# Causal attention as one run of 384 steps, with the score mask on GpSimd and packed row-max units, and a final norm in 16 pieces

## What was changed

- The attention's halves are no longer separate turns: 384 steps run on without a break, and values are multiplied two steps after their scores instead of one.
- Score tiles on the diagonal get no mask matmul. Their 128 diagonal columns are a matmul of their own over 128 operand rows, of which 16 new ones hold a coarse mask in blocks of 8 keys, and GpSimd clears what lies above the diagonal after exp (one affine_select of 4 heads x 128 in each diagonal step).
- A row-max unit of 128 keys holds 4 heads and one of 256 keys 2 heads, in one PSUM bank and one reduce: 38 units in a group instead of 48. Units are spread evenly over the steps and run 19 steps ahead of their scores, so that 60 units come before the first step, not 96.
- The residual is loaded and x3 stored in two pieces a sequence.
- The final norm works on 16 pieces of 512 rows, six loads ahead, in place, with 4 rows next to each other on a partition; loads and stores are issued by one queue.
- Semaphore increments that nothing waits for (ticks) are gone from all stages.

```diff
-                sp.sem_inc(ticks.sem, 1)
...
-    MAX_UNITS = [[(hd, t, kc) for hd in range(g * G, g * G + G) for t in range(NT) for kc in range(1 + (t >= 4))]
-                 for g in range(2)]
-    NM = len(MAX_UNITS[0])
-    def ring_uses(more):
-        steps, n = [], 0
-        for k in range(NS + 2):
-            gaps = [[] for _ in range(5)]
-            if more:
-                for gap in range(MAX_COUNTS[k]):
-                    gaps[gap].append(("max", n))
-                    n += 1
-            if k == 1:
-                gaps[0].insert(0, ("guard", 0, 1))
-            if k == 14 and more:
-                gaps[0].insert(0, ("guard", 1, 0))
-            if k >= 2 and STEPS[k - 2][2] == 4 * STEPS[k - 2][1] + 3:
-                gaps[2].insert(0, ("out", STEPS[k - 2][0] * 2 + STEPS[k - 2][1]))
-            steps.append(gaps)
-        return steps
-    MAX_COUNTS = [4] * (NS - 2) + [2] * 4
-    RING_USES = [ring_uses(more) for more in (False, True)]
-    PROLOGUE_ORDER = [("max", n) for n in range(2 * NM)]
-    PROLOGUE_ORDER.insert(NM + 1, ("guard", 1, 0))
-    ORDER = [[use for gaps in steps for gap in gaps for use in gap] for steps in RING_USES]
-    PROLOGUE_USES, USES = len(PROLOGUE_ORDER), len(ORDER[1])
-    assert USES % 3 == 0
...
+    HALVES = 2 * N
+    K_STEPS = HALVES * NS
+    GROUP_STEPS = NS // 2
+    GROUPS = 2 * HALVES
+    UNITS = [(h0, (4, 2, 1, 1)[t % 4 if kc or t < 4 else 3], t, kc) for h0 in range(G) for t in range(NT)
+             for kc in range(1 + (t >= 4)) if h0 % (4, 2, 1, 1)[t % 4 if kc or t < 4 else 3] == 0]
+    NM = len(UNITS)
+    SLOTS = 4 * GROUP_STEPS
+    UNIT_AT = {u * SLOTS // NM: u for u in range(NM)}
+    assert len(UNIT_AT) == NM
+    LEAD = 7
+    LAST = K_STEPS + 10
+    def step_of(k):
+        return STEPS[k % NS]
+    def is_diagonal(k):
+        g, c, j = step_of(k)
+        return j >= 4 * c
+    def output_of(k):
+        if not 0 <= k < K_STEPS:
+            return None
+        g, c, j = step_of(k)
+        return k // NS * 4 + g * 2 + c if j == 4 * c + 3 else None
+    def ring_uses(k):
+        gaps = [[] for _ in range(4)]
+        n = k + LEAD + GROUP_STEPS
+        if n // GROUP_STEPS < GROUPS:
+            for gap in range(4):
+                slot = n % GROUP_STEPS * 4 + gap
+                if slot in UNIT_AT:
+                    gaps[gap].append(("max", n // GROUP_STEPS, UNIT_AT[slot]))
+        if (k + LEAD) % GROUP_STEPS == 0 and 0 < (k + LEAD) // GROUP_STEPS < GROUPS:
+            gaps[1].insert(0, ("guard", (k + LEAD) // GROUP_STEPS))
+        if output_of(k - 3) is not None:
+            gaps[2].insert(0, ("out", output_of(k - 3)))
+        return gaps
+    AHEAD = [use for k in range(-LEAD - GROUP_STEPS, 0) for gap in ring_uses(k) for use in gap]
+    AHEAD.insert(NM + 2, ("guard", 0))
+    RING = {use: at for at, use in enumerate(
+        AHEAD + [use for k in range(LAST) for gap in ring_uses(k) for use in gap])}
+    DIAGONAL = {k: n for n, k in enumerate(k for k in range(K_STEPS) if is_diagonal(k))}
...
+            load_operands(0)
+            sp.wait_ge(aug_in[0][0].sem, aug_in[0][0].at(0, 11))
+            load_operands(1)
+            sp.wait_ge(aug_in[1][0].sem, aug_in[1][0].at(0, 11))
+            load_values(0)
+            load_operands(2)
+            guard_rows(0)
+            load_operands(3)
+            load_values(1)
+            for c in range(2):
+                load_residual(0, c)
+            for k in range(LAST):
+                i, in_sequence = k // (2 * NS), k % (2 * NS)
+                if k and k % GROUP_STEPS == 0 and k // GROUP_STEPS + 3 < GROUPS:
+                    sp.wait_ge(s_ready.sem, s_ready.at(k - 1, 1))
+                    load_operands(k // GROUP_STEPS + 3)
+                if (k + LEAD) % GROUP_STEPS == 0 and (k + LEAD) // GROUP_STEPS < GROUPS:
+                    guard_rows((k + LEAD) // GROUP_STEPS)
+                if k > NS and k % NS == 2 and k // NS + 1 < HALVES:
+                    sp.wait_ge(av_done.sem, av_done.at(k - 3))
+                    load_values(k // NS + 1)
+                for c in range(2):
+                    if k >= 43 + 8 * c and (k - 43 - 8 * c) % (2 * NS) == 0 and (k - 43 - 8 * c) // (2 * NS) + 1 < N:
+                        i = (k - 43 - 8 * c) // (2 * NS)
+                        sp.wait_ge(h3_added.sem, h3_added.at(8 * i + 6 + c))
+                        load_residual(i + 1, c)
+                    if k >= 49 + 8 * c and (k - 49 - 8 * c) % (2 * NS) == 0 and (k - 49 - 8 * c) // (2 * NS) < N:
+                        i = (k - 49 - 8 * c) // (2 * NS)
+                        sp.wait_ge(x3_done.sem, x3_done.at(2 * i + c))
+                        sp.dma_start(tiles_of(x3, i, c), x3s[:, 4 * c:4 * c + 4, :]).then_inc(x3_out[c].sem, 16)
...
+            def bank_of(use):
+                at = RING[use]
+                if at >= 3:
+                    pe.wait_ge(ring_read.sem, ring_read.at(at - 3))
+                return ring_bank[at % 3]
+            def row_max(group, u):
+                h, g = group // 2, group % 2
+                q, k = aug["q"][h % 2], aug["k"][h % 2]
+                if u == 0:
+                    pe.wait_ge(aug_in[g][h % 2].sem, aug_in[g][h % 2].at(h // 2, 11))
+                    if group < 2:
+                        pe.wait_ge(rows_set.sem, rows_set.at(group))
+                    elif group == 2:
+                        pe.wait_ge(rows_set_2.sem, rows_set_2.at(0))
+                h0, heads, t, kc = UNITS[u]
                 n_keys = min(512, P * (t + 1) - 512 * kc)
                 diagonal = n_keys == P * (t + 1) - 512 * kc
-                bank = ring_bank[at % 3]
-                pe.wait_ge(ring_read.sem, ring_read.at(i, at - 3))
-                mm = pe.matmul(bank[:, 0:n_keys], q[0:SCORE_ROWS, hd, t * P:t * P + P],
-                               k[0:SCORE_ROWS, hd, 512 * kc:512 * kc + n_keys], start=True, stop=not diagonal)
-                if diagonal:
-                    mm = pe.matmul(bank[:, n_keys - P:n_keys], eye_b[:, :], mask[:, 0, :], start=False, stop=True)
+                bank = bank_of(("max", group, u))
+                if n_keys == P:
+                    pe.matmul(bank[:, 0:heads * P], eye_b[:, :], mask[:, 0:heads, :], start=True, stop=False)
+                for n in range(heads):
+                    hd = g * G + h0 + n
+                    own = bank[:, n * n_keys:n * n_keys + n_keys]
+                    mm = pe.matmul(own, q[0:SCORE_ROWS, hd, t * P:t * P + P],
+                                   k[0:SCORE_ROWS, hd, 512 * kc:512 * kc + n_keys], start=n_keys > P,
+                                   stop=not diagonal or n_keys == P and n == heads - 1)
+                    if diagonal and n_keys > P:
...
+                        mm = pe.matmul(own[:, n_keys - P:n_keys], eye_b[:, :], mask[:, 0, :], start=False, stop=True)
                 mm.then_inc(ring_ready.sem, 1)
...
+            def scores(k, head):
+                g, c, j = step_of(k)
+                h = k // NS
                 lo, n = width(c, j)
                 pair, hh = head // 2, head % 2
                 hd = g * G + head
-                diagonal = j >= 4 * c
-                if k % 12 == 0 and head == 0:
-                    pe.wait_ge(guard_in[g].sem, guard_in[g].at(i, half))
-                bank = s_bank[pair]
-                if hh == 0:
-                    pe.wait_ge(exp_done.sem, exp_done.at(i, (half * NS + k - 1) * 2 + pair))
-                mm = pe.matmul(bank[:, hh, 0:n], aug["k"][half][0:ROWS, hd, j * P:j * P + P],
-                               aug["q"][half][0:ROWS, hd, lo:lo + n], start=True, stop=not diagonal)
-                if diagonal:
-                    mm = pe.matmul(bank[:, hh, 0:P], eye_b[:, :], mask[:, 1, :], start=False, stop=True)
+                if k % GROUP_STEPS == 0 and head == 0:
+                    pe.wait_ge(guard_in[g].sem, guard_in[g].at(h))
+                if hh == 0 and k >= 1:
+                    pe.wait_ge(exp_done.sem, exp_done.at(k - 1, pair))
+                keys, queries = aug["k"][h % 2][:, hd, j * P:j * P + P], aug["q"][h % 2][:, hd, lo:lo + n]
+                past = 0
+                if is_diagonal(k):
+                    past = P
+                    mm = pe.matmul(s_bank[pair][:, hh, 0:P], keys, queries[:, 0:P], start=True, stop=True)
+                if past < n:
+                    mm = pe.matmul(s_bank[pair][:, hh, past:n], keys[0:ROWS], queries[0:ROWS, past:n], start=True,
+                                   stop=True)
                 if hh == 1:
...
-            def values(i, half, k):
-                g, c, j = STEPS[k]
+            def values(k):
+                g, c, j = step_of(k)
+                h = k // NS
                 lo, n = width(c, j)
-                if k == 0:
-                    pe.wait_ge(v_in.sem, v_in.at(i, half))
-                pe.wait_ge(exp_done.sem, exp_done.at(i, (half * NS + k) * 2 + 1))
-                if j == 0:
```

(172 more changed lines are left out.)

382 lines of the change are left out of this document (105 added, 277 removed).

## The computation

```python
def _L1_attn_ref(x, W_kqv, m):            # x: 8 x 1024 x 256, 16 heads of 16
    k, q, v = jnp.split(x @ W_kqv, 3, axis=-1)
    ...
    rel = (jnp.arange(S)[None, :] - jnp.arange(S)[:, None]).astype(x.dtype)
    bias = m[None, :, :, :] * rel[None, None, :, :]
    score = jnp.einsum('bqhd,bkhd->bhqk', q, k) / scale + bias
    score = jnp.where(causal[None, None, :, :], score, -jnp.inf)
    attn = jax.nn.softmax(score, axis=-1)
    return jnp.einsum('bhqk,bkhd->bqhd', attn, v).reshape(B, S, D)

x = _layernorm(x + _L0_attn_ref(x, ...), axis=-1)
x = _layernorm(x + _L0_ffn_ref(x, ...), axis=-1)
x = _layernorm(x + _L1_attn_ref(x, L1_attn_W_kqv, L1_attn_m), axis=-1)
x = _layernorm(x + _L1_ffn_ref(x, ...), axis=-1)      # the last layer norm is final_norm
```

## Where the time went without the edit

| what | value |
|---|---|
| time, median of 3 runs | 3546.99 us (3542.47 to 3550.38) |
| time of the profiled execution | 3542.3 us |
| its span | 3540.5 us |
| PE, DVE, ACT, POOL busy over the span | 83%, 72%, 38%, 37% |
| first exp of the causal attention | 770.33 us |
| start of the first load of the final norm on the chain of waits | 3458.29 us |

### Profiler output for the unedited kernel

How to read it: one execution, slowest core, us unless ns; L and a number is a source line. 1 busy time by engine, 2 the same in 40 slices (tenths; PEclk the granted TensorE clock), 3 DMA queues, 4 the chain that set the end, 5 groups by cost and what they waited for, 6 DMA issues and landing times. The chain is left out here.

```text
span 3540.5 us, 49706 instructions
## 1 busy us (share of the span) xinstructions
PE 2932.8 (83%) x17796; PEld 1914.5 (54%) x17796; DVE 2553.1 (72%) x5175; ACT 1362.5 (38%) x2077; POOL 1295.0 (37%) x1288
## 2 busy tenths in 40 slices
PE   5887878689999999999956777534799999999990
PEld 3454444334444444444423545433699999999980
DVE  4788888498788788788717999958666666666643
ACT  2544444246556556555553444310112211221113
POOL 0233222300220220220226887803455555555532
PEclk8999999869999999999977776655899999999995
DMA  2223223354444444444211221220333343333226
GB/s 81 95 95 107 95 104 116 135 91 68 86 80 79 81 84 80 79 83 83 56 50 35 82 84 61 72 73 21 89 71 58 58 70 70 57 59 69 48 28 193
DMA packets 211086, 276.67 MB, mean 78 GB/s; under 512 B 38873, under 2 KB 170586, under 8 KB 207416
## 3 DMA queue, kind: packets, MB, share of 16 engines
q1 hardware_dynamic: 169624, 214.11, 24.3%
q0 software_dynamic: 32896, 51.01, 8.7%
q10 hardware_dynamic: 8320, 8.39, 0.7%
HBM read 164.04 MB, written 109.40 MB: 77 GB/s over the span
## 5 line engine op out<-in xcount | busy, mean ns | idle before, releaser
L1032 DVE TENSOR_REDUCE b_cmax<-b_ring 128x1 f32<-128x512 f32 (+3 forms) x1536 | 773.1, 552 | 178.6 <-PE b_ring L899 139.0
L1011 ACT ACTIVATE b_pt<-b_s 128x1024 f32<-128x1024 f32 (+3 forms) x768 | 607.6, 811 | 439.4 <-PE b_s L934 333.4
L899 PE MATMUL b_ring<-b_aug_k,b_aug_q 108*128 108x512 bf16 (+3 forms) x1536 | 513.5, 343 | 57.2 <-DVE b_aug_k L1118 25.8
L931 PE MATMUL b_s<-b_aug_q,b_aug_k 111*128 111x512 bf16 (+3 forms) x1536 | 496.0, 332 | 2.7 <-ACT b_pt L1011 2.5
L2254 ACT ACTIVATE e_hid<-e_h 128x512 f32<-128x512 f32 x320 | 192.0, 600 | 754.8 <-PE e_h L2212 719.8
L2171 POOL DMA_INDIRECT d_rows_all<-e_out,e_row x160 | 283.5, 1772 | 264.6 <-DVE e_out L2316 228.0
L2226 PE MATMUL e_o<-e_w_high,e_hid_high 128*128 128x256 f32 x1280 | 362.0, 283 | 0.0
L2226 PE MATMUL e_o<-e_w_low,e_hid_high 128*128 128x256 f32 x1280 | 361.6, 283 | 0.0
L2226 PE MATMUL e_o<-e_w_high,e_hid_low 128*128 128x256 f32 x1280 | 358.9, 280 | 0.0
L949 PE MATMUL b_av<-b_pt,b_v 128*32 128x512 f32 (+3 forms) x3072 | 329.6, 501 | 0.0
L1153 POOL TENSOR_TENSOR b_h<-b_xs,b_att 128x256 f32<-128x256 f32 x64 | 46.7, 729 | 763.3 <-DVEq L1058 710.0
(11 more groups left out here) (239 smaller groups left out, 5715.6 us busy)
## 6 DMA issues: line engine op xcount, KB each, us to landing
d_split<-a_parts SPq DMA_DIRECT2D x64, 384.0 KB, 2.6
b_aug_q<-d_split SPq DMA_DIRECT2D x192, 128.0 KB, 4.7
b_aug_k<-d_split SPq DMA_DIRECT2D x192, 128.0 KB, 7.3
d_v<-a_vs SPq DMA_DIRECT2D x8, 2048.0 KB, 6.4
b_v<-d_v SPq DMA_DIRECT2D x16, 1024.0 KB, 5.0
e_w_full<-in_w SPq DMA_DIRECT2D x16, 1024.0 KB, 5.8
a_xt<-in_xT SPq DMA_DIRECT2D x8, 1024.0 KB, 7.3
a_xs<-in_x SPq DMA_DIRECT2D x8, 1024.0 KB, 5.4
```

What stands on the lines that cost most here:

```text
L899: mm = pe.matmul(bank[:, 0:n_keys], q[0:SCORE_ROWS, hd, t * P:t * P + P], k[0:SCORE_ROWS, hd, 512 * kc:512 * kc + n_keys], start=True, sto ...
L931: mm = pe.matmul(bank[:, hh, 0:n], aug["k"][half][0:ROWS, hd, j * P:j * P + P], aug["q"][half][0:ROWS, hd, lo:lo + n], start=True, stop=no ...
L1011: act.activation(pt[:, k % 3, 2 * pair:2 * pair + 2, 0:n], s_bank[pair][:, :, 0:n], ACT.Exp).then_inc(exp_done.sem, 1)
L1032: dve.tensor_reduce(cmax[:, g, hd % G, t, kc:kc + 1], ring_bank[at % 3][:, 0:n_keys], AX.X, ALU.max).then_inc(ring_read.sem, 1)
```

## On the chip

Run time went down by 4.0%.

The changed kernel takes 3406.32 us (median of 4 runs, 3403.28 to 3407.66) against 3548.26 us: a ratio of 0.9601, 95% interval 0.9585 to 0.9618, so 142 us less.

A forecast was written before the change was run, and what follows sets the result against it. TensorE was taken as the attention's limit, with VectorE close behind. Attention halves 78, start 12, stage end 3, final norm 30 and ticks 1 summed to 124 us less: 3423 us, range 3380 to 3480 us.

The forecast's parts named there:

- Masks off TensorE: Attention scores: 1024 mask matmuls, each costing TensorE 0.06 us, worth about 60 us if VectorE allows it.
- Packed row-max units: Attention on VectorE: 20 of 96 reduces fewer a half, saving 2 to 3 us a half; narrow steps stay with VectorE.
- Values a step later, and no pauses between halves: Attention: later values take away waits for exp and pauses between halves go; no size of their own given.
- A half of 60.5 us: Attention: a half falls from 65.6 to 60.5 us, 5 us times 15.5, 78 us in all.
- GpSimd's clearing as the way to the other side: Attention diagonal: at 3.5 us a mask, values wait near 13 us a group, about 3700 us; chance of slower 0.03.
- Start of the attention and its end: Attention: thirty-six fewer units ahead of the first step give 12 us, the end of the stage 3 us.
- Final norm: Last stage: six loads ahead bring transfers to about full rate, from about 82 to near 52 us, 30 us less.
- Ticks: Removed semaphore increments that nothing waits for: 1 us less.

## Afterwards

### Why the prediction was right

The prediction was 3423 us (3380 to 3480) and faster; the kernel took 3406.32 us. The sum asked for 124 us less and 142 us were measured. Main cause: in the running attention TensorE and VectorE take turns at setting the pace, and the change takes work from both: mask matmuls from the one (38 us when they are put back alone), reduces from the other (35 us). A steady half (8 heads of one sequence; the attention has 16 halves) fell from 66.97 to 60.81 us, which with the last half makes 88 of the 137 us by which the two profiled executions differ; the final norm, whose loads now run ahead, gave 35, the shorter start 12 and the end of the stage 2.

**Masks off TensorE: right, and the bound was not reached.** The prediction read from the timeline that a 128-column mask matmul shows 0.22 us but holds the next one back only 0.06 us, so that 1024 of them are worth at most 60 us. With the masks alone put back on TensorE the changed kernel took 3446.77 us, 38 us more, or 0.04 us a mask, the clearing on GpSimd taken off against it. Part of the rest is time that TensorE otherwise spends waiting: its weight loads waited 13.1 us for VectorE's reduces in 800 us of that kernel, and 19.3 us without the masks. The Trainium skill, TensorE: Matmul & The Clock Gate, section Back-to-back issue gap, gives N / 2.4 + 2.5 ns for a lone matmul at full clock, 56 ns for 128 columns; the 0.06 us of the trace agrees. For a stream of weight loads and matmuls, which this kernel is, the same section gives about 81 ns for 128 columns; the trace has 0.06 us in such a stream, and the measurement decides.

**Packed row-max units: in the sum, but priced as if it were VectorE's own affair.** The prediction had 2 to 3 us a half of VectorE's time for 20 reduces less, and expected narrow steps to stay with VectorE; it gave no time for packing by itself. With one head a unit the changed kernel took 3441.16 us, 35 us more, and a steady half 63.04 us: 2.23 us for 20 reduces, 0.11 us each, where the reduces' own durations differ by 3.0 us a half. So three quarters of what VectorE saved came out as time, even though in the changed kernel VectorE is busy only 84% and TensorE 99%. The time went at the ring of PSUM banks between the two: in 800 us TensorE's weight loads waited 45.9 us for reduces without packing and 19.3 us with it. Without packing the full steps (512 queries scored) were no longer (11.78 and 11.06 us for four, against 11.92 and 11.32), the diagonal ones (512 down to 128 queries) 0.4 to 0.8 us longer for four. It reads as if VectorE's free time in full steps can't be brought to diagonal steps over a ring of three banks; no run had a deeper ring. Before the runs I still expected at most 25 us here, and that was wrong.

**Values a step later, and no pauses between halves: right in sign, small.** With the values one step behind again the kernel took 3412.98 us, some 6 us more, which the intervals don't fully separate from nothing; the traces have 0.33 us a half. With masks, units and distance all put back it took 3481.04 us, and its attention from first exp to last output copy 15 us less than before: that is the unbroken run and even spread, with the clock of the next paragraph in it. The seams of the kernel before look far worse (3.93 us between two exps that elsewhere are 2.5 apart), but at a seam TensorE and VectorE went on with row-max units, work that otherwise lengthens other steps: the half behind a seam in the middle of a sequence took 65.2 us before and 64.9 us in that kernel.

**Left out of the sum: TensorE's clock.** Before, once in each of seven sequences, TensorE stood idle for 2.35 us while VectorE did the layer-norm statistics of the sequence that had ended, and right after it the granted clock fell from 2.4 to 1.2 GHz for 3.4 us (five times) or 6.8 us (twice). In the running attention of the changed kernel the longest idle time is 1.1 us and the clock stays up. In the kernel with masks, units and distance put back the idle time was 1.36 us and the clock fell in four of seven sequences; there a half with a fall took 67.3 us and one without 65.7. By that price some 13 of the 88 us are clock, an estimate; the prediction had no term for it, and no run took it alone.

**A half of 60.5 us: 60.1 measured, in part by luck.** From the first exp to the last output copy it is 961.6 us, 88 less than before where the prediction had 78. The prediction took 5 us off each of 15.5 halves of 65.6 us; that average mixed halves of 67.0 us with a last one of 46.7 us. The change made the former 6.2 us shorter and the latter 4.2 us longer, and the two errors partly cancel. Nor were the 5 us added up: the prediction named up to 3.8 us for masks and 2 to 3 for packing, and had no figure for the pauses, which it expected to go. VectorE's 51 us of a half came out (51.1 us busy); of TensorE's 56 us no row was the source, and it was busy 60.1 us.

**GpSimd's clearing as the way to the other side: it did not come.** One takes 635 ns, not the 3.5 us that this would have needed. In 800 us of the changed kernel TensorE's weight loads waited 1.6 us for it in all. These are rows of the waits there (total, times, longest):

```profile
POOL b_pt L1116 <- ACT b_pt L989: 366.4, 203, 5.8
...
PEld b_s L935 <- ACT b_pt L989: 119.6, 165, 0.8
...
PEld b_av L956 <- POOL b_pt L1116: 1.6, 6, 0.3
```

GpSimd waits for ScalarE's exp, not TensorE for GpSimd.

**Start of the attention and its end: 12 and 3 us predicted, 12.0 and 2.1 us measured.** The first exp comes at 758.3 us and not 770.3; that it agrees to a tenth is luck, as with the same attention and another final norm it came at 754.5 and 758.2 us. Counted from the first reduce of the stage it is 50.1 us and not 62.6. With unpacked units and so 76, not 60, ahead of the first step it was 52.9 us. Those 76 hold the same columns as 60 packed ones, so 9.7 us come from having less row-max work ahead of the first step and 2.8 us from packing it.

**Final norm: 30 us predicted, 35 measured.** The cause was right: before, two buffers let the DMA engines idle while statistics and scaling ran (busy 0.6, 205 GB/s over the 82 us). Now they are busy 0.92 at 358 GB/s and the stage takes 47.0 us where 52 was said. With two loads ahead and all else as changed the kernel took 3449.31 us, 43 us more, and the stage 91.6 us: longer than before, since a piece is now half as large and two of them are in flight. With rows 128 apart and so packets of 1 KB in place of 4 KB the kernel took 3404.68 us, no difference. The depth made the gain, not the layout; working in place and one queue for loads and stores were not taken back by any run. The Trainium skill, DMA: Bandwidth & Descriptors, section Specifications, puts the least transfer for line rate at 512 B. In this case's traces packets of 1 KB, above that size, moved 336 GB/s over the stage and packets of 4 KB 358 GB/s, which is near but not the same; the kernel's time did not show it.

**Ticks: 1 us predicted, nothing seen.** The 1606.3 us between attention and final norm, which lost only ticks, did not change. The same stretch was 1606.0 to 1608.3 us in the other kernels without ticks, so 1 us more or less can't be told.

### What to carry to other kernels

When two engines are joined by a short ring, compare them step by step and not by their shares over the stage: an engine that is busy 84% can set the pace of some of the steps, here of the diagonal ones, and then most of each fixed cost that it is spared comes out as time. Look also for TensorE's longest idle time and at the granted clock right behind it, since a fall there costs time of its own. Price a matmul by the distance to the start of the next one, not by its own duration, and count a stage's gain for its steady part and its last part apart. Where load, statistics and scaling of a piece, up to the issue of a later load, form a chain of 11 us of which the load is under 5, put more loads ahead before caring for the layout of packets; and do not cut pieces smaller without adding loads.

### What was not expected of the hardware

- A reduce from PSUM over 4 x 128 elements with four results takes 689 ns, nearly the same as one over 512 with one result (685 ns). The three further results of one instruction cost 4 ns.
- The issue of a DMA on SyncE's queue took 0.34 to 0.5 us at first and up to 1.3 us later in the final norm of the changed kernel, and its last six stores 12.8 us together; with 1 KB packets this came sooner and most later issues took 1.28 us. Timeline of that queue with 1 KB packets:

```profile
3367.49 0.38 SPq L2328 DMA_DIRECT2D out<-o_r  x1
3367.91 0.51 SPq L2330 DMA_DIRECT2D o_r<-d_rows_all  x1
...
3379.10 1.28 SPq L2330 DMA_DIRECT2D o_r<-d_rows_all  x1
3380.42 1.28 SPq L2328 DMA_DIRECT2D out<-o_r  x1
```

The total stayed the same, so this reads as the queue being held by the transfers; no run tested that.

- TensorE's granted clock fell right after its longest idle times: after all seven of 2.35 us in the kernel before, and after four of seven of 1.36 us with masks, units and distance put back. It did not fall after any of the 1.1 us in the changed kernel, nor after the seven of 1.5 us with the values one step behind, so the length of one wait doesn't settle it. Each fall lasted 3.4 or 6.8 us.
